# Where the diagonal products of a local convolution run: beside a linear stage, or inside the axial attention

### What is the reference?

```python
q = x @ Wq.T + bq
k = (x @ Wk.T + bk) * scaling
v = x @ Wv.T + bv
lepe = conv_general_dilated(v, Wlepe, padding=((2, 2), (2, 2)), feature_group_count=C) + blepe
...
attn_w = softmax(einsum('bhqnd,bhknd->bhnqk', qr, kr) + mask_w)
v1 = einsum('bhnqk,bhknd->bhqnd', attn_w, vr)
attn_h = softmax(einsum('bqwnd,bkwnd->bwnqk', qr, kr) + mask_h)
out = einsum('bwnqk,bkwnd->bqwnd', attn_h, v1)
out = out.reshape(B, H, W, C) + lepe
return out @ Wo.T + bo
```

### Which lines change?

The first block's diagonal chunks and VectorE steps leave the linear stage. In the attention, either block's chunk c stands in item 2c + 1 of that block's first pass, and VectorE's steps are dealt out from the fifth item of a block on.

```diff
-LOCAL_BESIDE_LINEAR = 5
+LOCAL_EVERY = 2
...
                     ins.then_inc(moved_act, 1)
-                    if m == 0 and ob == CB - 1:
-                        local.begin(act, 0, c)
...
                     mm.then_inc(done, 1)
-                    if m == 1 and ob == CB - 1:
-                        if c == 0:
-                            wait_moved(pe, CB * (NCH - 1))
-                        local.chunk_on_tensor(pe, 0, c)
...
-                    if m == 1 and c >= 2:
-                        if c == 2 and ob == 0:
-                            wait_moved(dve, CB * (NCH - 1))
-                        local.steps(dve, 0, LOCAL_BESIDE_LINEAR)
...
         AHEAD = 2
-        SECOND_CONV = 2 * NI
+        ITEMS_OF_BLOCK = 2 * NI
+
+        def local_chunk(i):
+
+            b, at = divmod(i, ITEMS_OF_BLOCK)
+            c, beside = divmod(at, LOCAL_EVERY)
+            return (b, c) if c < NCH and beside == LOCAL_EVERY // 2 else None
...
                             scores(i + AHEAD)
-                        if SECOND_CONV <= i < SECOND_CONV + NCH:
-                            local.chunk_on_tensor(pe, 1, i - SECOND_CONV)
+                        if local_chunk(i):
+                            local.chunk_on_tensor(pe, *local_chunk(i))
                         turn(i)
...
                         permutes(i)
-                        if SECOND_CONV <= i < SECOND_CONV + NCH:
-                            local.begin(act, 1, i - SECOND_CONV)
+                        if local_chunk(i):
+                            local.begin(act, *local_chunk(i))
...
-                    b = 0 if i < SECOND_CONV else 1
-                    items_left = (b + 1) * SECOND_CONV - i
+                    b, at = divmod(i, ITEMS_OF_BLOCK)
+                    items_left = ITEMS_OF_BLOCK - at
                     left = len(local.left[b])
-                    share = -(-left // (items_left * 3)) if b == 0 or i >= SECOND_CONV + 3 else 0
+                    share = -(-left // (items_left * 3)) if at >= 2 * LOCAL_EVERY else 0
                     local.steps(dve, b, share)
```

### What did one profiled run look like?

One profiled execution on the slowest core, in us unless ns is written; L12 is line 12 of the kernel. 1 busy time (PEld: TensorE's weight loads), 2 busy tenths in 40 slices (PEclk: granted clock), 3 DMA queues, 4 the chain that ended last, 5 costly groups with the idle time before them and its releaser, 6 DMA issues. The chain is left out here.

```text
span 2994.6 us, 59375 instructions
## 1 busy us (share of the span) xinstructions
PE 2596.4 (87%) x23458; PEld 1426.4 (48%) x23458; DVE 2228.8 (74%) x2747; ACT 1695.0 (57%) x2727; POOL 390.8 (13%) x332
## 2 busy tenths in 40 slices
PE   6994999889999999999999687847777789878978
PEld 2441343445545555555666353423333454566565
DVE  6878889678988898898888522277777733776786
ACT  3001101189999999999999104044444432587663
POOL 0000000000000000000000001078888820000000
PEclk9996999989999999999999888959999999878857
DMA  4230321230110101011010204598898830000002
GB/s 159 76 132 36 125 109 46 73 116 4 42 42 7 39 7 42 4 42 42 7 39 7 82 2 132 146 367 305 317 339 315 332 120 1 5 2 2 2 2 113
DMA packets 98610, 282.91 MB, mean 94 GB/s; under 512 B 12172, under 2 KB 44428, under 8 KB 94452
## 3 DMA queue, kind: packets, MB, share of 16 engines
q0 software_dynamic: 42112, 152.08, 13.8%
q1 hardware_dynamic: 43036, 106.25, 11.8%
q10 hardware_dynamic: 13216, 20.97, 2.0%
HBM read 231.92 MB, written 47.34 MB: 93 GB/s over the span
## 5 line engine op out<-in xcount | busy, mean ns | idle before, releaser
L978 ACT ACTIVATE att_exp<-att_scores,att_affine_now 128x1368 f32<-128x1368 f32 x771 | 1034.5, 1402 | 13.6 <-PE att_scores L909 12.4
L909 PE MATMUL att_scores<-att_q_stack,att_k_stack 128*32 128x456 f16 x9276 | 816.0, 359 | 26.7 <-DMA att_k_stack<-unit_parts 17.7
L943 PE MATMUL att_pv<-att_exp,att_v_stack 128*32 128x456 f32 x4608 | 772.3, 548 | 0.8 <-issue 0.8
L1040 DVE TENSOR_TENSOR att_exp_sum<-att_exp_sum,att_exp 128x1368 f32<-128x1368 f32 x384 | 607.9, 1583 | 20.3 <-ACT att_exp L978 2.6
L923 PE MATMUL att_pv<-att_exp_sum,att_pick 128*32 128x456 f32 x1158 | 539.5, 548 | 0.0
L909 PEld LDWEIGHTS att_scores<-att_q_stack,att_k_stack 128*32 128x32 f16 x9276 | 345.7, 96 | 398.3 <-ACT att_exp L978 217.4
L1743 DVE SCALAR_TENSOR_TENSOR dcn_val<-dcn_gathered,corners_weight,dcn_val 128x256 f32<-128x256 f32 x864 | 348.7, 477 | 105.8 <-ACT dcn_val L1702 105.7
L397 PE MATMUL conv_pm<-conv_points,conv_w_points 128*128 128x504 f32 (+2 forms) x928 | 404.3, 596 | 23.9 <-DVE conv_spare L693 18.2
L1683 POOL DMA_INDIRECT dcn_gathered<-corner_table,corners_index x288 | 371.6, 1290 | 213.6 <-SPq L1676 126.1
L1036 DVE TENSOR_TENSOR att_exp_sum<-att_exp 128x1368 f32<-128x1368 f32 x192 | 303.9, 1583 | 112.6 <-ACT att_exp L978 112.6
L397 PEld LDWEIGHTS conv_pm<-conv_points,conv_w_points 128*128 128x128 f32 x928 | 177.7, 193 | 252.7 <-issue 224.8
(11 more groups left out here) (252 smaller groups left out, 2634.9 us busy)
## 6 DMA issues: line engine op xcount, KB each, us to landing
corner_table<-off_x_turned SPq DMA_DIRECT2D x64, 256.0 KB, 3.8
conv_w_even<-in_w_v SPq DMA_DIRECT2D x12, 960.0 KB, 5.0
att_q_stack<-unit_parts SPq DMA_DIRECT2D x36, 256.0 KB, 6.1
att_k_stack<-unit_parts SPq DMA_DIRECT2D x36, 256.0 KB, 7.0
unit_parts<-conv_stage ACTq DMA_DIRECT2D x8, 1024.0 KB, 4.0
conv_w_odd<-in_w_v SPq DMA_DIRECT2D x12, 640.0 KB, 6.2
conv_w_even<-in_w_k SPq DMA_DIRECT2D x12, 384.0 KB, 3.1
att_v_stack<-v_turned SPq DMA_DIRECT2D x9, 512.0 KB, 9.3
```

The lines of the kernel that those rows point to most:

```text
L909: mm = pe.matmul(sc[k:k + HD, mt % 2, c, 0:QC], ks[:, s, mt * P + k:mt * P + k + HD], qs[:, s, BEGIN[nb] + c * QC:BEGIN[nb] + (c + 1) * QC ...
L943: mm = pe.matmul(pv[c * HD:(c + 1) * HD, slot, 0:QC], vs[s][:, mt, :], e[:, mt % R, c, :], start=mt == 0, stop=mt == MT - 1)
L978: act.activation(e[:, mt % R, :, :], sc[:, mt % 2, :, 0:QC], ACT.Exp, scale=rate, bias=cur[:, slot, 1:2]).then_inc(exped, 1)
L1040: dve.tensor_tensor(t, t, e[:, at + k, :, :], ALU.add).then_inc(added, 1)
```

### How fast was the old version?

| | before |
|---|---|
| median of 3 runs | 3020.03 us |
| lowest and highest | 3003.56 to 3026.3 us |
| the profiled execution's own time | 2996.41 us |
| its span | 2994.6 us |
| granted TensorE clock, mean | 0.916 |
| TensorE busy | 2596.4 us (87%) |
| VectorE busy | 2228.8 us (74%) |
| ScalarE busy | 1695.0 us (57%) |

### Did it help?

Run time went up by 1.9%.

The changed kernel takes 3068.8 us (median, 3066.17 to 3076.55) against 3011.8 us before (median of four runs, one more than ahead of the prediction); the ratio of the two is 1.0194, with a 95% interval of 1.0134 to 1.0254. It is slower by about 57 us.

A forecast was written before the change was run, and what follows sets the result against it. Linear stage taken as TensorE-bound, attention's first block as VectorE-bound; 47 us saved against the attention's added cost, with the second block, gave +20 (no overlap) to -27 (full). Likeliest +5 on 3020: 3025 us, range 2990 to 3055.

The forecast's parts named there:

- what leaves the linear stage: Linear stage, bound by TensorE: eight chunks of 14 matmul records, 5.8 us each, leave it, taking 47 us off the path.
- full overlap: Attention's first pass: a pair's two items overlap fully and take 11.6 us; eight pairs cost 29 us, all together -27.
- the price of VectorE's steps: Attention's first block, bound by VectorE: items 4 to 23 take 5.7 us instead of 3.9; eight second-pass items cost 14 more.
- some overlap puts the likeliest case at +5: Whole kernel: an outcome between +20 (no overlap) and -27 (full overlap), taken as +5 us on 3020.
- no-overlap case: Attention's first pass: pairs go from 7.8 towards 14.4 us, eight cost 53 us; all together +20 us.
- The mis-sized term: Attention's first pass: a pair without overlap takes 14.4 us, its chunk item priced at 8.73 us from successive bias copies.
- The pair of before: Attention's first pass in the kernel before: two items take 7.8 us, at 3.9 us an item by VectorE's rate.
- worth nothing without overlap: Attention's second block: spreading its consecutive chunks gains nothing without overlap, and 23 us with it.
- The strongest way to the other side: Attention: pairs overlap fully because two score tiles run ahead, giving 2993 us; faster by over 1% was given 0.17.
- a further risk upward: TensorE's granted clock: 0.84 in the unsaturated stretch against 1.00 where chunks are packed; no time was given for it.

### Why was the prediction wrong?

The prediction was 3025 us (2990 to 3055), most likely no change; measured were 3068.8 us, 1.9% slower, outside the range.

**The main cause of the outcome: the copy of a finished chunk stands ahead of the next item's exponentials in ScalarE's order.** With only the copy put behind those exponentials (and the convolution steps starting one item later), the changed kernel took 2994.2 us, 0.9926 of the kernel before; with only the steps starting later it took 3058.9 us, 1.0173. So the place of one instruction, 16 times over, is worth about 74 us by these ratios, each to the kernel before on the same chip, and 71 by the lengths of the stages: more than the whole loss of 57. The kernel before has the same order, but its chunks in consecutive items; what the copy's place is worth there, no run shows. ScalarE stood 122.6 us in the attention waiting at these copies, against 50.0 with the copy behind. The Trainium skill says in "Perfetto Trace Analysis", section "Tensor Engine Instruction (MATMUL, LD_WEIGHTS)", that ScalarE and VectorE run strictly first in, first out. The trace agrees: 10.64 us of ScalarE's idling before a copy, with the exponentials following at once behind it.

**Right: what leaves the linear stage.** Forecast were 47 us, from eight chunks of 14 matmul records at 0.41 us in a stage that TensorE bounds; the stage went from 138.1 to 91.0 us, 47.1 less. (Eight times the 5.8 us of a chunk is 46.4 and not 47, and with full overlap eight pairs cost 30 and not 29; neither matters here.)

**Right: the price of VectorE's steps.** The second pass of the attention was to cost 14 us more by VectorE's rate, over its first eight items, and cost 14.7, some 10 of it there. Moving the 60 steps alone made the kernel 27 us slower.

**Wrong: "some overlap puts the likeliest case at +5".** The prediction bounded a pair of items, one with a chunk of diagonal products and one without, by 11.6 us (full overlap) and 14.4 (none, 8.73 + 5.7), and took a value between. It had even named the mechanism, the copy ahead of the exponentials, and then set the time a little on the optimistic side of its own no-overlap case, which would have been 3040 us. There was less than no overlap: most pairs took 16 to 18 us, and the first pass grew by 63.6 us where 53 had been forecast without overlap.

**The mis-sized term: 14.4 us was not the worst case.** The 8.73 us came from a stretch where chunks follow one another. There the chain of copy, exponentials and division runs while TensorE does the next chunk, so it is hidden in the 8.73. With an item without a chunk behind, nothing covers it: TensorE idles 2.98 us for the division, and after that its own records of the item take 4.2 us instead of 2.9, and those of the next chunk 7.6 to 8.2 instead of 6.25 in the pairs of 17.4 to 17.7 us. With the chunks left in consecutive items, and all else as changed, the kernel took 3025.9 us, 1.0030 of before, with TensorE busy 60.00 of 60 us over them. The pair of before was sized low as well, and hid a part of this: 7.8 us is the rate in the middle of the first pass, but its 16 divisions follow one another every 4.72 us in the mean, 9.4 us a pair. From there 14.4 us would have made about 40 us in eight pairs and not 53; 63.6 were measured.

**Wrong for the same reason: the second block.** Spreading its chunks was "worth nothing without overlap": an item with a chunk and one without were priced at 14.4 us wherever they stand. With only these chunks spread, the kernel before became 20 us slower (ratio 1.0066), and their pass went from 126.2 to 142.3 us.

**The rival was one order of instructions away.** The strongest way to the other side, full overlap by the scores that run ahead, was priced at 27 us less than before (2993 us). With the copy behind the exponentials the pairs take 11.4 to 11.9 us in most cases, TensorE and VectorE are both busy for over 95% of the stretch, and the time is 24 us less (2994.2 against 3018.2). The work that runs ahead was there; the copy kept it from being used.

**Named and not priced: the clock.** The prediction called the granted clock "a further risk upward" and gave it no term. In most of the first pass it was 0.81, and 1.00 in the like stretch with the copy behind. The lower clock was no first cause, since it came back when only the copy was moved and TensorE's idling with it went; but it carried half of what the order cost. Between the two kernels that differ in the copy's place alone, the two passes with chunks lose 71 us: 35 are TensorE's idling, and 36 are the same work taking longer on TensorE.

Put together by stages, the change is -47 us in the linear stage, +78 in the first block and +18 in the second. Of the first block's 78, about 30 are the steps (its passes grew by that much with the steps moved alone), and the other 48 the spread chunk products. That makes +49 of the 57 between the medians; no run here places the other 8.

### What carries over to other kernels?

When work from one engine is slipped between the items of a pipeline, look where the instruction that collects its result stands in the collecting engine's order: a copy that waits for that work must stand behind whatever the next item needs from the same engine. Do not take the price of an inserted piece from a stretch where such pieces follow one another, since each hides the other's waiting chain; price one piece alone, by following the chain from its end to the next instruction of the engine that did it. And where a no-overlap sum and a full-overlap sum lie on either side of no change, find which instruction decides between them before taking the middle.

### What did the runs show of the hardware?

A short idling costs TensorE more than its length. After 2.98 us of waiting for the division, the same four turning records took 1.12 us that had taken 0.60 before it, and the 32 records of the product with V 1.93 instead of 1.11. The Trainium skill, "TensorE: Matmul & The Clock Gate", section "What's actually happening", states two levels of the clock, 1.2 and 2.4 GHz; the records, 1.9 and 1.7 times as long after the idling, agree with a fall from the upper to the lower.

A TensorE that is not the bottleneck can look busy because its records are then the longer ones. In the changed kernel, a stretch that VectorE bounds (20.00 of 20 us busy) had a granted clock of 0.59, with TensorE busy 15.58 us; with the chunks in consecutive items, the stretch in which TensorE always has a chunk ahead (60.00 of 60 us) had 1.00. The 1120 matmul records of the attention's second pass kept TensorE busy 76.45 us at a granted clock of 0.58 in the changed kernel, and 62.96 us at 0.75 before.
